# Routing three quarters of the rows in the last batch of the first attention, and loading two experts there

### What is the reference?

```python
# attention of layer 0, per batch: q = xt @ Wq.T in 8 heads, keys and values are q itself
logits = (scores * cmask + (1 - cmask) * NEG) * rmask
out = softmax(logits) @ v, heads joined, @ Wo.T        # h: 2048 rows of 512
# experts of layer 0, each row takes the 2 best of 8
probs = softmax(h @ w_router);  topk_w, topk_i = top_k(probs, 2)
coef = one_hot(topk_i) weighted with topk_w / sum(topk_w)
for e in range(8):
    hid = silu(h @ w_gate[e]) * (h @ w_up[e])          # 512 -> 352
    y += coef[:, e] * (hid @ w_down[e])                # 352 -> 512
x = x + y
```

### What was edited?

It does six things.

1. *Buffers.* `g.W`, the room for the eight experts' high and low halves, is allocated ahead of the first attention, whose own buffers now lie in seven eighths of it (`Arena`). Three staging buffers instead of one hold whole experts; `SETS` says which expert uses which. One is a buffer of its own, one lies where expert 7's halves will be, one where expert 6's will be.
2. *Routing in two parts.* `EARLY = 12` row tiles are routed in the last batch of the first attention, by a plan of its own (`closing`): VectorE's choice at slot 0, TensorE's counts and ScalarE's exponential at slot 8, VectorE's coefficients and places at slot 17. GpSimd then issues 24 of the 32 scatters. The other four row tiles follow in `layer0_routed`.
3. *Loads.* Experts 0 and 1 are loaded in the opening of the attention, behind batch 1's assembly; experts 2 to 4 in the routed block ahead of the first tile, 5, 7 and 6 behind the loads of tiles 1, 3 and 4.
4. *Splits.* Experts 0 to 2 are split ahead of the loop, experts 3 to 7 in tiles 0 to 4, behind each tile's own work.
5. *Waits.* TensorE's tile i waits for the low halves of experts 0 to i only, and at first for the memsets of the hidden tiles (`hidden_clear`). Each padding has a semaphore of its own, for which the load of tile i < 8 waits. SyncE waits for all 32 scatters as before.
6. *Pieces* of layer 1's weights start at tile 8 instead of 1. The routed block's semaphores are cleared in the second attention.

```diff
+SETS = (0, 1, 2, 0, 1, 2, 1, 0)
+EARLY = 12
...
+        closing = c.plan(18, {0: ("route",), 5: ("recip",), 8: ("rank",), 9: ("spread",), 11: ("rows",), 13: ("out",),
+                              16: ("logit",), 17: ("place",)}, ())
...
                 a.assemble(sp, b1, a.A, a.a_in, (H, L, H))
+                for e in range(2):
+                    load_expert(sp, g, experts, e)
...
                 rows(Batch(0, 1))
+                routing_constants(nc, pool, g)
...
+                pool.wait_ge(placed, 1)
+                scatter_rows(nc, g, 0, EARLY)
...
+                def route(n):
+                    dve.wait_ge(g.desc_in, 16)
+                    route_vector(nc, dve, r, route_chain, g.logits, 0, EARLY)
+                    choices(nc, dve, r, route_chain, 0, EARLY, routed)
+
+                def place(n):
+                    dve.wait_ge(exped, 1)
+                    coefficients(nc, dve, g, route_chain, 0, EARLY)
+                    dve.wait_ge(ranked, 1)
+                    dve.wait_ge(g.consts_set, 11)
+                    places(nc, dve, r, route_chain, a.bn[0], 0, EARLY)
+                    dve.sem_inc(placed, 1)
...
+                load_expert(sp, g, experts, 2)
+                for e in (3, 4):
+                    sp.wait_ge(w_lo, 3 * (e - 2))
+                    load_expert(sp, g, experts, e)
                 sp.wait_ge(tabled, 1)
-                sp.wait_ge(scattered, 16 * 2 * NT)
-                sp.wait_ge(pads, 16 * (E + 2))
+                sp.wait_ge(g.scattered, 16 * 2 * NT)
+                sp.wait_ge(g.dummy_in, 32)
...
+                    if i < E:
+                        sp.wait_ge(pads[i], 16)
...
+                    if i in (1, 3, 4):
+                        e, taken = {1: (5, 2), 3: (7, 3), 4: (6, 4)}[i]
+                        sp.wait_ge(w_lo, 3 * (taken + 1))
+                        load_expert(sp, g, experts, e)
...
                 pool.wait_ge(placed, 1)
...
+                scatter_rows(nc, g, EARLY, NT)
+                pool.wait_ge(padded, 1)
                 for e in range(E):
                     Q.indirect_dma_start(out=g.slots[:, :],
                                          out_offset=bass.IndirectOffsetOnAxis(ap=r.pad_i[:, e:e + 1], axis=0),
-                                         in_=ZB[:, :], in_offset=None).then_inc(pads, 16)
-                pool.wait_ge(scattered, 16 * 2 * NT)
+                                         in_=ZB[:, :], in_offset=None).then_inc(pads[e], 16)
+                pool.wait_ge(g.scattered, 16 * 2 * NT)
                 for h in (*HH, *HL):
-                    Q.memset(h[:, F0:3 * P], 0.0).then_inc(consts_set, 1)
-                pool.wait_ge(pads, 16 * (E + 2))
+                    Q.memset(h[:, F0:3 * P], 0.0).then_inc(hidden_clear, 1)
...
                 pe.wait_ge(tabled, 1)
-                pe.wait_ge(consts_set, 15)
-                pe.wait_ge(w_lo, 3 * E)
+                pe.wait_ge(hidden_clear, 4)
                 tile = None
                 for i in range(MT):
+                    if i < E:
+                        pe.wait_ge(w_lo, 3 * (i + 1))
...
+                    if 3 <= i + 3 < E:
+                        split(i + 3)
```

319 lines of the change are left out of this document (195 added, 124 removed).

### What did one profiled run look like?

How to read it: one execution, slowest core, us unless ns; L and a number is a source line. 1 busy time by engine, 2 the same in 40 slices (tenths; PEclk the granted TensorE clock), 3 DMA queues, 4 the chain that set the end, 5 groups by cost and what they waited for, 6 DMA issues and landing times. The chain is left out here.

```text
span 2034.6 us, 31719 instructions
## 1 busy us (share of the span) xinstructions
PE 1639.2 (81%) x10238; PEld 955.5 (47%) x10238; DVE 1083.7 (53%) x1992; ACT 584.8 (29%) x1095; POOL 276.3 (14%) x343
## 2 busy tenths in 40 slices
PE   5788888887007999956677787878799999999998
PEld 1232222322004555542334444434577777777776
DVE  5455555561544454325355545654566665666665
ACT  0333334343242222123343333343021212121111
POOL 4111111100561222221110011110000000000000
PEclk7899999998558999966698898989799999999999
DMA  4122222100698998462110111110580000000000
GB/s 156 47 59 59 58 58 58 42 11 11 221 349 177 194 220 189 67 196 62 32 42 15 39 31 42 42 42 22 95 138 11 11 0 10 10 10 0 10 11 11
DMA packets 195482, 145.35 MB, mean 71 GB/s; under 512 B 126492, under 2 KB 163120, under 8 KB 195336
## 3 DMA queue, kind: packets, MB, share of 16 engines
q1 hardware_dynamic: 179000, 109.84, 21.1%
q0 software_dynamic: 15632, 34.30, 7.8%
q10 hardware_dynamic: 768, 0.13, 0.0%
HBM read 50.95 MB, written 41.56 MB: 45 GB/s over the span
## 5 line engine op out<-in xcount | busy, mean ns | idle before, releaser
L1723 PE MATMUL d_bank<-XTh,d_wgu 128*128 (+1 forms) x1408 | 243.6, 273 | 1.3 <-DMA d_wgu<-gu_rows 1.3
L1810 ACT ACTIVATE d_SG<-d_bank 128x256 f32<-128x256 f32 x264 | 101.4, 384 | 382.5 <-PE d_bank L1723 303.2
L300 DVE TENSOR_REDUCE a_NM<-a_bn 128x1 f32<-128x512 f32 x256 | 163.4, 686 | 84.3 <-PE a_bn L214 81.2
L1872 DVE SCALAR_TENSOR_TENSOR d_HF<-d_bank,d_SG 128x256 f32<-128x256 f32 x264 | 112.2, 425 | 171.0 <-ACT d_SG L1810 151.6
L1723 PE MATMUL d_bank<-XTl,d_wgu 128*128 (+1 forms) x704 | 191.9, 273 | 0.0
L282 ACT ACTIVATE a_EX<-a_bt 128x512 f32<-128x512 f32 x256 | 143.9, 597 | 148.5 <-PE a_bt L233 148.1
L968 PE MATMUL b_G<-b_wgh,R 128*128 x312 | 78.9, 321 | 106.0 <-issue 106.0
L1723 PEld LDWEIGHTS d_bank<-XTh,d_wgu 128*128 128x128 f16 x1408 | 137.8, 98 | 19.2 <-issue 1.8
L251 PE MATMUL a_bc<-a_EX,a_V 128*64 128x512 f32 x512 | 142.3, 635 | 0.0
L214 PE MATMUL a_bn<-a_B,a_A 97*128 97x512 f16 x256 | 99.5, 421 | 46.4 <-DVE a_NM L300 28.9
L1879 DVE TENSOR_TENSOR d_H_l<-d_HF,d_H_h 128x256 f16<-128x256 f32 x264 | 112.4, 426 | 9.0
(11 more groups left out here) (291 smaller groups left out, 3213.0 us busy)
## 6 DMA issues: line engine op xcount, KB each, us to landing
b_stage<-in_L_ffn_w_gate SPq DMA_DIRECT2D x8, 704.0 KB, 7.2
b_stage<-in_L_ffn_w_up SPq DMA_DIRECT2D x8, 704.0 KB
a_xb<-in_x SPq DMA_DIRECT2D x8, 512.0 KB, 3.7
a_A<-a_H SPq DMA_DIRECT2D x64, 64.0 KB, 2.9
a_B<-a_H POOLq DMA_DIRECT2D x64, 64.0 KB, 2.6
a_CT<-a_CS SPq DMA_DIRECT2D x32, 128.0 KB
b_stage<-in_L_ffn_w_down SPq DMA_DIRECT2D x8, 512.0 KB
x<-x_rows SPq DMA_DIRECT2D x8, 512.0 KB, 11.7
```

The costliest lines, as they stand in the source:

```text
L300: self.nc.vector.tensor_reduce(self.NM[:, s * cols:(s + 1) * cols], self.bn[s % 2][:, :].rearrange("p (k n) -> p k n", k=cols), AX, ALU.ma ...
L1723: mm = MM(b[:, w * CH:(w + 1) * CH], wgu[:, f, w, KF * s + k, :], X[m][:, k, toks], start=(w == 0 and k == 0 and i == 0), stop=(k == KF - ...
L1810: nc.scalar.activation(SG[k % 3][:, :], GU[(f + 3) % 4][:, 0:CH], ACT.Silu, scale=1.0 / WS).then_inc(silu, 1)
L1872: V.scalar_tensor_tensor(out=HF[:, :], in0=b[:, CH:2 * CH], scalar=1.0 / WS, in1=SG[k % 3][:, :], op0=ALU.mult, op1=ALU.mult).then_inc(mul ...
```

### What were the times without the change?

| what | value |
|---|---|
| median of 3 runs | 2037.23 us (2032.44 to 2039.86) |
| profiled execution, its own time | 2036.38 us |
| its span | 2034.6 us |
| mean granted clock of TensorE | 0.909 |
| TensorE busy (matmuls) | 1639.2 us, 81% |
| VectorE busy | 1083.7 us, 53% |
| ScalarE busy | 584.8 us, 29% |
| GpSimd busy | 276.3 us, 14% |

### What did the forecast say?

It took the 98.1 us from last logits to first expert tile, with scatters blocked by low halves, as the stretch to cut: 2036.4 - 55.1 + 0.6 + 0.5 + 1.0 + 6.1 + 1.0 = 1990.5 us, range 1976 to 2006.

### Did it help?

Faster: a run takes 1.7% less time than it did.

The changed kernel takes **2001.2 us** (median of four runs, 1998.75 to 2005.23); the kernel before 2037.74 (median of four). The ratio is **0.9826, with a 95% interval of 0.9807 to 0.9846**: 1.7% faster. The forecast was 1990.5, its range 1976 to 2006. The profiled execution took 1998.75 us with a span of 1997.0, 37.6 less than the 2034.6 of before; the forecast's sum came to 45.9 less.

A forecast was written before the change was run, and what follows sets the result against it.

The forecast's parts named there:

- The block: After the last logits: a scatter starting under a row of low halves waits for its end; fifth late scatter some 14 us.
- The rival of scatters that aren't blocked: Late scatters run through at 1.28 us each, first matmul at +31.5, 11.5 us less: 1979 us; chance 0.18.
- The gap: From last logits to first expert tile: 43 us where 98.1 was, so -55.1 (-52 to -57).
- The late route and the low halves: VectorE behind the last logits: memset ends +1.1, places +7.3, low halves start +12.1 and run to +26.5.
- The rival of GpSimd holding the attention open: Early scatters at 1.675 us each end at 522.6, barrier 6.8 us late: 1997 us; chance 0.17, including another few us in the loop.
- Two equal ways: First tile at +43 both by GpSimd's paddings and memsets and by SyncE's padding and tile 0 load.
- The loop: Five expert splits make VectorE the bound by 1.2 us a tile, +6.1, plus +1.0 for expert 6's load.
- The waits for weights: In the loop, expert 6's load comes late for ScalarE in tile 3: +1.0 (0 to 6).
- The attention's end: Last contexts' transfers run beside the early scatters, which finish 2.2 us before the attention ends: +0.5 (0 to 3).
- The cover of the early route: In the last batch, VectorE's route ahead of the reciprocal is covered with 1.0 us to spare; TensorE's counts cost +0.6 (0.3 to 1.6).
- the opening: Loading two experts there is barely covered ahead of batch 2's input; with GpSimd's mask rows, +1.0 (0 to 5).

The follow-up runs named there:

- hold: Changed kernel, but VectorE makes no low half before all 32 scatters have landed; 1997.42 us in a single run.
- tt: Changed kernel, with experts 0 to 2's low halves made by plain two-tensor subtraction, leaving out the weights' scale; 1997.44 us in a single run.
- place10: Changed kernel, with the early row tiles' coefficients and places at slot 10 of the last batch instead of 17; 2015.91 us, 0.990 of the kernel before.
- early8: Changed kernel, with eight row tiles routed early instead of twelve, places still at slot 17; 2002.70 us in a single run.
- hold_mem: As hold, and VectorE instead of GpSimd clears the hidden tiles; 2001.11 us, 0.983 of the kernel before.
- sp_first: As hold_mem, and SyncE loads tiles 0 to 2 ahead of experts 3 and 4; 1991.81 us, 0.9777 of the kernel before.
- p10e8: Changed kernel, with both places at slot 10 and only eight row tiles routed early; 2019.03 us in a single run.
- best: hold_mem with loads ordered tile 0, expert 3, tiles 1 and 2, experts 4 and 5; experts 0 and 1 loaded before the last contexts; 1991.51 us, 0.9786.
- swap: Changed kernel, with GpSimd issuing the eight paddings ahead of the eight late scatters; 2003.36 us in a single run.
- gap4: Changed kernel; low halves wait for four late scatters, expert 3 split before the loop, tile 0 loaded before expert 4, VectorE clears hidden tiles; 1992.85 us, 0.9784.
- gap: Changed kernel, with VectorE's low halves waiting until the first four late scatters have landed; 1997.78 us, 0.9804 of the kernel before.
- fill: Changed kernel, with six small unused VectorE instructions between the table and the first low half; 1997.06 us in a single run.

### Why was the prediction right, and where it was off?

**The block: right here, and the term too; as a rule only half.** The fifth late scatter was caught, took "some 14 us" and ended 0.85 behind the ninth low half. The rival of scatters that aren't blocked fell with it. The prediction counted two instances for the block; the trace of before has seventeen, each ended 0.84 or 0.85 behind a low half. But sixteen of them lay under a single low half. That a transfer waits "across a row" for its end rested on one row of three, and it is no rule: in hold and six more kernels the transfers passed one for each low half. That the changed kernel's row of nine caught its transfer in the long form again was luck, since nothing in the prediction tells the two forms apart.

The Trainium skill (SBUF — State Buffer, Who interferes with whom) says that tensor_tensor was not seen to stall DMA issue; tt, with 14.94 us under plain two-input subtractions, differs from that, for these instructions. Of VectorE's two-port modes the same section of the Trainium skill says that whoever issues first gets the shared pair for the whole instruction and the other fully blocks. No run shows whether the low halves run in such a mode; a wait for the end of one of them, as in hold, would agree with that, the 14.94 across nine of them would not.

**The gap: -52.3 instead of -55.1.** The late route and the low halves took what was forecast (536.48 - 525.29 = 11.2 from the memset's end to the low halves, where +1.1 to +12.1 was 11.0). 2.3 of the 2.8 missing are the barrier, which I had left at the +0.6 of before: "inside the attention ..., with 2.2 us to spare" counted GpSimd's last issue, not the drain behind it. place10 and early8, whose drains ended before the last logits, show the wait back at 0.46. The rival of GpSimd holding the attention open was true in this small part; its own cause, a slower pace of the scatters, was not.

**Two equal ways, one of them hidden.** The prediction put the first tile at +43 by GpSimd's order and by SyncE's; hold_mem's theory then took the first as what decides. hold_mem took GpSimd's way out and gained nothing; sp_first changed SyncE's order as well and gained 16.7 us in the gap. The forecast of this stretch came out because both ways ended within 2 us of each other, and the profile does not show which of them released the first tile: padding 0 issued at 555.74, tile 0's load 4.3 later (I had taken 3.5 for it) and the matmul 7.6 behind that; memsets done at 565.9.

**The loop: +7.0 for 7.1, by luck: its terms were each off.** VectorE did become the bound. But 1.62 + 0.67 + 0.47 + 4.81 = 7.57 left out its wait for TensorE's output ahead of the output row, though it stands in the earlier trace rows. With it the long tiles come out, 7.57 + 1.26 = 8.83 (8.74 measured; the second, 8.80, has 1.01 and 0.21); the short ones are 7.57 + 0.32 + 0.23 = 8.12 (8.10 and 8.17), the 0.23 being the wait for matmuls that partly run at the low clock. That makes 5 x (8.36 - 6.53) = +9.2 where the prediction had +6.1. Some 2.4 came back at the first two pieces, whose long tiles took 9.43 and 8.75 us before and 8.73 and 7.04 now. The waits for weights, for which I had +1.0, cost next to nothing: ScalarE waited 1.59 us for expert 6's, and VectorE 0.21 for ScalarE behind it.

**The attention's end: +3.9 instead of +0.5.** This is the mis-sized term that made most of the miss, and it is the same in all nine kernels with this attention. 1.25 us of it are the last contexts' way through DRAM beside the scatters: from the first issue to the reciprocal 6.53 us instead of 5.28, and 5.27 again in place10 and p10e8, whose scatters are over by then. 3.3 more stand in ScalarE's copy of 518.97, which waits for transposes that TensorE ended at 515.99. It comes 4.05 behind their start, where in the kernel before it came 0.72 behind:

```profile
511.48 1.07 PE L516 MATMUL a_pp<-identh,R 128*128 128x128 f16 x16 [1.54 <-DVEq L651]
...
512.20 1.02 ACT L563 ACTIVATE a_XTh<-a_pp 128x1024 f16<-128x1024 f16 x1 [1.63 <-PE a_pp L516]
```

Some 0.7 came back between the two, from the reciprocal to the transposes. That the scatters cause the wait shows in more than early8: in the ten kernels whose 24 early scatters run into the attention's end (the nine and best) the copy starts 3.5 to 3.8 us behind the last of them, whether the transposes started 2.8 or 4.3 us ahead of it; in early8, place10 and p10e8, whose scatters are over, it starts 0.72 behind the transposes. How the scatters do it is open (below).

**The cover of the early route: right.** From the sixth to the seventh logits, where the early route and its counts lie, all nine kernels take 48.6 us, and before took 48.25: +0.36, for which the prediction had +0.6. The reciprocal came at 461.06 instead of the 458.6 forecast, later by the opening's 1.1 us and 1.4 more that the middle batches lost (first to sixth logits 287.1 us instead of 285.7). Neither is shown to come from the change: the nine kernels differ among themselves by 5 us in the opening and have 284.0 to 287.6 in the middle. So the +1.1 in the opening does not confirm the +1.0 either.

**Why the time fell at the upper end.** Of the 8.3 us between the sum and the profiled execution, 3.4 are the attention's end, 2.8 the gap (2.3 the barrier), 1.2 the middle, 1.0 behind the loop; the last two are within what equal code shows. The median of the runs lies 2.5 above the profiled one.

### What carries over to other kernels?

When two orders lead to the same instant, taking away one shows nothing: work out both, and move them together. Work moved ahead of a barrier has to be finished there by its engine's drain, not by its last issue. Where another engine becomes the bound of a loop, its period is its work and the waits between its steps, which the trace of before already shows.

### What was not expected of the hardware?

**The drain behind indirect transfers.** GpSimd's drain ended 8.9 us behind the last of 24 scatters (524.36 against 515.50; 8.9 in place10, too) and 8.3 behind the last of 16 (early8: 511.0 against 502.77).

**Two forms of the block.** A transfer that starts under a row of two-input VectorE instructions either waits for the row's end (4.62, 14.20 and 14.94 us) or passes at the end of one of them, some 0.85 us behind it. In the seven kernels with the long form a row of low halves caught each time the fifth transfer behind the barrier (before, after, place10, early8, p10e8 and tt a scatter, swap a padding); in the seven with the short form (hold, hold_mem, sp_first, best, gap4, gap and fill) it caught the seventh transfer or a later one. Before had both: behind the long one, a single low half let a scatter pass. Idle time of VectorE ahead of the row doesn't decide it (fill), nor the kind of transfer (swap), nor the form of the instruction (tt). Nor does how far into the row the transfer starts (0.19 to 1.04 us in the long form, 0.11 to 1.08 in the short), nor whether ScalarE copies beside it (idle in before, which has the long form; busy until 542.55 in gap, whose seventh scatter started at 541.66 and passed). Whether the count of transfers, or the time since the first, decides is open.

**Hand-overs that stand still.** In place10 ScalarE and VectorE waited 12.6 and 15.4 us for matmuls that by the trace were done, in p10e8 12.4 and 15.6. Scatters began ahead of the wait in both; in place10 it ended while they still ran (493.6, the last scatter at 502.6), in p10e8 1.8 us behind the last (494.4 against 492.6). place10's last such wait, of ScalarE's, ended at 506.25, 3.7 behind the last scatter, as the copy at the attention's end does (3.5 to 3.8). No transfer and no instruction recorded there explains it, and nothing was tried that tells it apart; it stays open.

**How far equal code agrees.** The last logits came between 518.58 us (sp_first) and 524.49 (gap) in the nine kernels whose attention is the same, 521.90 in the changed kernel. A difference of up to 6 us between single profiles ahead of the last logits says nothing of an edit behind it.
